# Bucket attention in a decoder kernel: the order of VectorE's side steps, and how the bucket numbers are made

**Trace summary.** One profiled execution on the slowest core, in us unless ns is written; L12 is line 12 of the kernel. 1 busy time (PEld: TensorE's weight loads), 2 busy tenths in 40 slices (PEclk: granted clock), 3 DMA queues, 4 the chain that ended last, 5 costly groups with the idle time before them and its releaser, 6 DMA issues. The chain is left out here.

```text
span 2444.7 us, 48336 instructions
## 1 busy us (share of the span) xinstructions
PE 2053.4 (84%) x17362; PEld 1270.4 (52%) x17363; DVE 1348.3 (55%) x3264; ACT 1119.6 (46%) x2404; POOL 475.6 (19%) x535
## 2 busy tenths in 40 slices
PE   1788778769999996777769999999999999964991
PEld 0444445445666664544435555555555556553671
DVE  1687787734555554478864555555555555541223
ACT  0666777634555552345543444445454445420110
POOL 2566556410000001144430000000000000003002
PEclk9899999959999996999989999999999999977996
DMA  6000000003120000000000000000000000044102
GB/s 160 1 2 1 0 0 0 2 14 99 32 89 29 18 6 1 1 1 0 0 6 7 7 7 12 6 6 6 6 6 6 6 12 1 1 163 156 35 28 60
DMA packets 50461, 60.82 MB, mean 25 GB/s; under 512 B 9849, under 2 KB 44974, under 8 KB 49918
## 3 DMA queue, kind: packets, MB, share of 16 engines
q1 hardware_dynamic: 47366, 53.74, 7.1%
q0 software_dynamic: 3008, 5.91, 0.8%
HBM read 51.11 MB, written 8.52 MB: 24 GB/s over the span
## 5 line engine op out<-in xcount | busy, mean ns | idle before, releaser
L1998 PE MATMUL la_side<-la_wkv,la_inT 128*128 128x512 f32 (+1 forms) x512 | 243.9, 599 | 0.0
L2276 ACT COPY la_pT<-la_pPT 128x400 f32<-128x400 f32 x246 | 121.9, 496 | 259.0 <-PE la_pPT L2029 258.5
L1986 PE MATMUL la_side<-la_inT,la_wkv 128*128 128x461 f32 x512 | 225.6, 565 | 0.8 <-ACT la_inT L2251 0.8
L2166 DVE CUSTOM_DVE_ANT_0 la_pr<-la_pS,la_mb 100x461 f32<-100x461 f32 x256 | 148.1, 636 | 132.5 <-PE la_pS L2016 132.5
L2267 ACT ACTIVATE la_pr<-la_pr,la_nm 100x461 f32<-100x461 f32 x256 | 172.4, 680 | 0.0
L2340 POOL TENSOR_TENSOR la_xb<-io_X,la_bo 100x256 f32<-100x256 f32 x16 | 11.7, 729 | 786.6 <-DVE io_X L2155 786.6
L1018 DVE TENSOR_REDUCE ca_nm<-ca_pS 100x2 f32<-100x722 f32 x128 | 116.2, 908 | 85.9 <-PE ca_pS L905 84.1
L2029 PEld LDWEIGHTS la_pPT<-io_ident,la_pr 100*128 100x128 f32 x984 | 110.1, 141 | 102.5 <-issue 97.5
L2128 DVE COPY la_v<-la_side 128x512 f32<-128x512 f32 (+1 forms) x128 | 88.3, 690 | 131.1 <-PE la_side L1998 129.7
L1090 ACT ACTIVATE ca_pr<-ca_pS,ca_nm 100x361 f32<-100x361 f32 x256 | 129.8, 560 | 64.6 <-DVE ca_nm L1018 62.8
L2029 PE MATMUL la_pPT<-io_ident,la_pr 100*128 100x100 f32 x984 | 125.5, 249 | 1.4 <-issue 1.4
(11 more groups left out here) (359 smaller groups left out, 4219.4 us busy)
## 6 DMA issues: line engine op xcount, KB each, us to landing
rf_w<-in_L_ffn_W SPq DMA_DIRECT2D x16, 1024.0 KB, 14.3
ca_cn<-in_ctx SPq DMA_DIRECT2D x16, 256.0 KB, 2.7
far_cn<-in_ctx SPq DMA_DIRECT2D x16, 256.0 KB, 2.7
rows_in<-io_zero SPq DMA_DIRECT2D x20, 128.0 KB, 4.5
rb_xr<-rows_in POOLq DMA_DIRECT2D x20, 128.0 KB, 2.3
rows_out<-rb_yr SPq DMA_DIRECT2D x20, 128.0 KB, 1.7
ea_wcT<-in_t_L_ffn_conv_W SPq DMA_DIRECT2D x1, 2048.0 KB
la_wkv<-in_L_xattn_Wkv SPq DMA_DIRECT2D x1, 2048.0 KB
```

Source lines behind the costliest of these rows:

```text
L1986: last = nc.tensor.matmul(pf[:, 0:SK], wkv[:, k, e * P:(e + 1) * P], inT[:, k, :], start=k == 0, stop=k == KD - 1)
L1998: last = nc.tensor.matmul(pf[0:keys[c], :], inT[:, k, c * P:c * P + keys[c]], wkv[:, k, o:o + 512], start=k == 0, stop=k == KD - 1)
L2166: ins = nc.vector.tensor_tensor_reduce(out=pr[m % 4][:, e, 0:SK], in0=pS[0:T, 2 * (m % 2) + e, 0:SK], in1=mb[b][:, :], scale=-1.0, scalar= ...
L2276: nc.scalar.copy(pT[m % 2][:, e, :], src[:, 0:NC * T]).then_inc(s_PT, 1)
```

**Old kernel.**

- time, median of 3 runs: 2447.04 us (2441.94 to 2450.59)
- the profiled execution: 2446.64 us, span 2444.7 us
- TensorE busy in the span: 2053.4 us (84%)
- VectorE busy in the span: 1348.3 us (55%)
- ScalarE busy in the span: 1119.6 us (46%)
- GpSimd busy in the span: 475.6 us (19%)

**Task.**

```python
q = (x @ Wq.T + bq).reshape(B, S, H, Dh)          # B 16, S 100, H 16, Dh 16
v = (x @ Wv.T + bv).reshape(B, S, H, Dh)
qa = jnp.concatenate([q, jnp.ones((B, S, H, 1), q.dtype)], axis=-1)
proj = jnp.einsum('bshe,en->bshn', qa, hyperplanes)
bits = (proj >= 0).astype(jnp.int32)
buckets = jnp.einsum('bshn,n->bsh', bits, 2 ** jnp.arange(NH, dtype=jnp.int32))   # NH 6
scores = jnp.einsum('bhsd,bhtd->bhst', q, q) / jnp.sqrt(jnp.float32(E))
same = (b_hs[:, :, :, None] == b_hs[:, :, None, :]).astype(scores.dtype)
attn = jax.nn.softmax(scores * (NB - 2 + same), axis=-1)                          # NB 64 buckets
out = jnp.einsum('bhst,bhtd->bhsd', attn, v)
x = _layernorm(x + out, axis=-1)
```

**Patch.** The hash step makes its bits in one comparison of the projection with the negated last row of the hyperplanes, and the shared bank is released after it; a plain product with the powers of two and the sum follow on SBUF, and a semaphore of its own, `s_bk`, reports the buckets. The diagonals are made in four parts, one a quarter, and TensorE waits for each part. VectorE's quarter is split: the steps `fq` and `fh` run between the shifted scores and their maxima, `bo` after them, and the normalization of batch i - 2 follows the first quarter of batch i (before, that of i - 1 followed the last quarter). Two batches instead of one run ahead of VectorE's loop.

```diff
@@ tensor
-                        pe.wait_ge(s_dg, i + 1)
+                    pe.wait_ge(s_dg, n + 1)
@@ vector, step "fh"
-                                                hb[:, :].unsqueeze(1).broadcast_to([T, NH, NHP]), ALU.add)\
-                            .then_inc(s_df, 1)
-                        dv.wait_ge(s_df, 2 * i + 1)
-                        nc.vector.scalar_tensor_tensor(out=pj[:], in0=pj[:], scalar=0.0, in1=pw[:], op0=ALU.is_ge,
-                                                       op1=ALU.mult).then_inc(s_df, 1)
-                        dv.wait_ge(s_df, 2 * i + 2)
-                        nc.vector.reduce_sum(bk[b][:], p3, AX).then_inc(s_R, 1)
+                                                hb[:, :].unsqueeze(1).broadcast_to([T, NH, NHP]), ALU.is_ge)\
+                            .then_inc(s_R, 1)
+                        dv.wait_ge(s_R, n + 1)
+                        nc.vector.tensor_tensor(pj[:], pj[:], pw[:], ALU.mult).then_inc(s_df, 1)
+                        dv.wait_ge(s_df, i + 1)
+                        nc.vector.reduce_sum(bk[b][:], p3, AX).then_inc(s_bk, 1)
@@ vector
+                def maxima(i, m):
+                    n = i * NQ + m
                     dv.wait_ge(s_mx, n + 1)
                     nc.vector.reduce_max(mx[m][:], A[m][:], AX, negate=True).then_inc(s_A, 1)
 
                 def body(i, b):
                     for m in range(NQ):
-                        small = side.steps(i, m)
+                        fronts = [x for x in side.steps(i, m) if x[0][0] == "f"]
+                        backs = [x for x in side.steps(i, m) if x[0][0] == "b"]
                         if m == NQ - 1:
-                            for name, n in small[:1]:
-                                step(name, n, i + 1 if name[0] == "f" else i - 1, 1 - b)
-                            small = small[1:]
+                            for name, n in fronts:
+                                step(name, n, i + 1, 1 - b)
                         weigh(i, b, m)
-                        for name, n in small:
-                            step(name, n, i + 1 if name[0] == "f" else i - 1, 1 - b)
-                        if m == NQ - 1 and not (isinstance(i, int) and i == 0):
-                            normed(i - 1)
+                        if m < NQ - 1:
+                            for name, n in fronts:
+                                step(name, n, i + 1, 1 - b)
+                        maxima(i, m)
+                        for name, n in backs:
+                            step(name, n, i - 1, 1 - b)
+                        if m == 0 and not (isinstance(i, int) and i < 2):
+                            normed(i - 2)
...
+                nc.vector.tensor_scalar(hb[:], hb[:], -1.0, None, ALU.mult)
...
-                over_batches(dv, body)
+                over_batches(dv, body, 1, 2)
+                normed(NB - 2)
@@ gpsimd
                 def diagonals(i, b):
-                    po.wait_ge(s_R, side.read_of(i, "fh"))
-                    nc.gpsimd.tensor_tensor(dg[b][:], ident[0:T, 0:T].unsqueeze(1).broadcast_to([T, NH, T]),
-                                            bk[b][:, :].unsqueeze(2).broadcast_to([T, NH, T]), ALU.mult)\
-                        .then_inc(s_dg, 1)
+                    po.wait_ge(s_bk, i + 1)
+                    for m in range(NQ):
+                        h = slice(HQ * m, HQ * (m + 1))
+                        nc.gpsimd.tensor_tensor(dg[b][:, h, :], ident[0:T, 0:T].unsqueeze(1).broadcast_to([T, HQ, T]),
+                                                bk[b][:, h].unsqueeze(2).broadcast_to([T, HQ, T]), ALU.mult)\
+                            .then_inc(s_dg, 1)
```

More of the change, by code:

```diff
@@ L166, in above, with over_batches @@
         eng.wait_ge(sem, n)
[L169 to L176, removed]
+def over_batches(eng, body, apart=1, lead=1):
+    for i in range(lead):
+        body(i, i % 2)
+    turns = (NB - lead - apart) // 2
+    with eng.Fori(0, turns) as j:
+        body(2 * j + lead, lead % 2)
+        body(2 * j + (lead + 1), (lead + 1) % 2)
+    for i in range(lead + 2 * turns, NB):
         body(i, i % 2)
@@ L1538, in bucket_attention @@
         s_mv, s_ln, s_rs, s_x = (sem(n) for n in ("ln_stats", "ln_log", "ln_rstd", "x_done"))
+        s_bk = sem("buckets_ready")
         s_dv, s_dq, s_df, s_pl = sem("setup_chain"), sem("quad_chain"), sem("step_chain"), sem("pool_chain")
```

**Forecast.** VectorE was taken to set the pace. Removing 1.8 us of its waits over 15 periods gives 27 us, plus about 2 for the diagonals in parts: 2447 becomes 2418 us, range 2405 to 2431.

**Outcome.** The edit saved 1.6% of the run time.

The change brings the median from 2448.82 us (four runs of the kernel before) to 2410.32 us (2405.48 to 2418.05, four runs): a ratio of 0.9842, 95% interval 0.9819 to 0.9865, so 33 to 44 us less. The profiled execution after has a span of 2403.8 us.

The account below looks back on a forecast made before the run.

Parts of the forecast that it names:

- two waits of VectorE: VectorE's waits per batch, 1.20 us for the value projection and 0.60 us for the inverse deviation, go: 27 us over 15 periods.
- the diagonals in parts: GpSimd's four parts total the old 2.86 us but deliver the first after about 0.7 us; mostly at the start, about 2 us.
- VectorE sets the pace: In the steady batches, 13.43 us apart, VectorE is the busiest engine: 46.2 of 56 us, against TensorE's 41.7.
- The cheaper bits bring nothing: Hash step on VectorE: the new plain product should still wait for GpSimd's two masks, so nothing is gained.
- The second thought: If the hash step's plain product does not wait, another 1 us per batch goes, about 2404 us; chance one in five.
- a collision of the residual sum with a diagonal part: On VectorE against GpSimd; with TensorE's order as limit, both waits return and 0.5 us per batch is added, 2455 us.
- The likeliest loss, TensorE's order as the limit: TensorE's order limits and the residual sum collides with a diagonal part: 0.5 us per batch more, 2455 us; slower 0.03.

**Why the prediction was right in direction and too small in its sum.**

The prediction said 2418 us (2405 to 2431), from 2447; measured were 2410.32 us. The time lies in the range, but the sum, 29 us, was too small: 38.5 us were gained, 34.4 us of them measured inside the stage. (The stage is the bucket attention, from VectorE's setting of the ones at its start to the next stage, in one profiled execution of each kernel.) That it came so near is in part luck. The two terms of the sum, 27 us for two waits of VectorE and 2 us for the diagonals in parts, together brought 23.7 us in the stage, not 29; another 10.7 us came from the new order of the steps, which had no term.

The main cause of the gain is that VectorE, which sets the pace, lost two waits per batch, and that GpSimd's diagonals, delivered in parts, kept TensorE from standing idle for them and from the lower clock that followed. The waits do not do it alone: with the two waits taken away and the diagonals in one piece, 6.6 us were gained in the median and 5.6 us in the stage; with the diagonals in parts as well, 23.7 us in the stage; with the new order of the steps on top, 34.4 us. The parts without the rest were not run; in the trace before, between 1085 and 1225 us, the only waits listed for VectorE are those two (12.0 and 6.6 us in all).

- **VectorE sets the pace, and its two waits go.** Right: in the trace before, VectorE stood idle in a batch for 1.20 us before the value step and for 0.60 us before the normalization, and neither is in the steady batches after. Each was real: with the late release put back, VectorE waited 0.7 us a batch again and the stage took 12.5 us more; with the normalization put back, 0.6 us a batch and 8.1 us.
- **The cheaper bits bring nothing, because their product with the powers of two waits for GpSimd's masks.** Right in the trace, though the bits were not put back by themselves. The plain product takes 1.44 us, no less than the fused comparison and product before (1.31 us), and ends 0.11 us after the masks. With the second mask moved out of its way it took 0.26 us. The Trainium skill, page "SBUF — State Buffer", section "Who interferes with whom", says that a VectorE instruction with two SBUF inputs contends with a GpSimd instruction that reads SBUF; the runs agree, by 0.26 against 1.44 us for this product. The second thought, that a product without the wait would be worth another 1 us a batch, was wrong: with the second mask moved, the stage got 1.6 us shorter in all, since 0.33 us a batch came back as a wait for the values and 0.53 us at the residual sum, which then met the diagonals.
- **The diagonals in parts matter mostly at the start, about 2 us.** This is the step that failed. At the start they do bring 2.0 us (TensorE's first product with the diagonals starts 8.4 us after the ones were set, 10.4 us before). But with the parts alone undone the stage took 14.5 us more and the kernel 2426.23 us, and on the kernel with only the two waits taken away the parts brought 18.1 us of the stage. The first part took 0.85 us, where 0.7 was forecast, which matters little. A single piece lands 2.86 us after it is begun, behind the bucket sum, whatever VectorE saves elsewhere. TensorE waited 0.55 us for it in a batch of the kernel before; with VectorE ahead it waited about 1.4 to 1.9 us in most batches, and in the runs where it did, its clock was granted below full speed for part of the batch (0.52 over 7 us behind one such wait of 1.86 us), so that the score products took 1.54 us instead of 0.84 and VectorE waited for them. The clock is what cost: with only the parts undone, TensorE waited 1.37 to 1.43 us in each batch from the third to the fifteenth, and the six of them at a granted clock of 1.00 took 11.53 to 11.84 us, as with the parts, the seven at 0.87 12.68 to 12.81 us. The prediction counted TensorE's wait for the diagonals at the start alone; as long as VectorE was late, VectorE never waited for scores in the steady batches.
- **The order of the steps had no term in the sum.** It is worth 10.7 us of the stage, the difference between the whole change and the two waits plus the parts (a kernel that also kept the old bits): 7.7 us over the batches and 3.0 us behind the start of the last diagonals. The prediction named a collision of the residual sum with a diagonal part as a way to lose; in the old order this happens (0.85 us), and the new order, with one more maximum ahead, moves the sum past the last part (0.43 us). That shows 0.42 of the 0.5 us a batch. The rest, and the 3.0 us at the end, were not taken apart.
- **The likeliest loss, TensorE's order as the limit, did not come.** With the whole change TensorE is busy for 85% at full clock and VectorE for 94%, and between 1085 and 1210 us no wait of VectorE is put down to TensorE. It was near with the two waits taken away alone: there VectorE waited 13.2 us in this stretch for scores, and all but 6.6 us of the gain were lost.

**What to carry to other kernels.**

When a wait on the pacing engine is taken away, look at what another engine still waits for and what lands at a fixed time behind some step of the pacing engine: here the diagonals, 2.86 us long behind the bucket sum. In one piece they cost 14.5 of the 34.4 us of the stage, and in the old order of the steps 18.1 of 23.7 us. Delivering them in the pieces in which they are used cost 0.43 us of GpSimd time a batch (3.29 against 2.86 us) and brought 14.5 us. And place operations of two SBUF operands on VectorE where GpSimd is idle: a small product took 1.44 instead of 0.26 us and a residual sum 0.96 instead of 0.43 us for nothing but their place.

**What the runs showed of the hardware.**

A short wait of TensorE cost little by its length and much by the clock that could follow it. In the kernel with the two waits taken away alone, the granted clock read 1.00 before a wait of 1.86 us and 0.52 over the 7 us behind it, so that the score products took 1.54 us instead of 0.84, although TensorE was busy for 92% of those 7 us. In the kernel after with the diagonals back in one piece, batches with the same wait (1.38 us) took 11.54 us at a granted clock of 1.00 and 12.81 us at 0.87.

VectorE's 96-column product, which has two SBUF operands, waited for GpSimd's mask to end. It took 1.31 us in the kernel before, 1.44 us after, 0.99 us in a batch with the diagonals in one piece, and ended 0.11 to 0.12 us behind the masks in all three; with no mask running it took 0.26 us.
